# Tile 10's reciprocal moved ahead of tile 9's last column tap in a normalise, shift and blur kernel

## The diff under test

`blur(t, {k: [...]})` runs what is listed under k behind the tile's vector step k. Steps 0 and 1 are the row taps, 2, 3 and 4 the column taps. Tile 10's reciprocal goes from behind step 4 of tile 9 to behind step 3. No operation is added, removed or resized.

```diff
                 finish(9)
-                blur(9, {4: [(finish, 10)]})
+                blur(9, {3: [(finish, 10)]})
                 blur(10, {2: [(finish, 6)]})
                 blur(6, {0: [(finish, 11)]})
                 blur(11)
```

## The program it belongs to

```python
# x: (32, 384, 64, 64) f32; offset: one (dx, dy) for each of 48 positions of 8 channels
def _gn(v, G=32, eps=1e-5):
    B_, C_, H_, W_ = v.shape
    g = v.reshape(B_, G, C_ // G, H_, W_)
    m = jnp.mean(g, axis=(2, 3, 4), keepdims=True)
    s = jnp.var(g, axis=(2, 3, 4), keepdims=True)
    return ((g - m) / jnp.sqrt(s + eps)).reshape(v.shape)
...
# _L0_conv_ref(inp, offset):
off_round = jax.lax.stop_gradient(jnp.round(offset))
out = _displace(inp, off_round.astype(jnp.int32))      # whole shift, zeros come in
frac = offset - off_round
...
kern = jnp.exp(-(dx * dx + dy * dy) / (2.0 * SIGMA ** 2))   # 3x3 for each position
kern = kern / jnp.sum(kern, axis=(1, 2), keepdims=True)
...
out = jax.lax.conv_general_dilated(out, kern, ..., feature_group_count=C)
...
x = x + _L0_conv_ref(_gn(x), L0_conv_offset)
```

## Where the time went without the edit

| what | before |
|---|---|
| time, median of 3 runs | 152.81 us (152.64 to 152.94) |
| time of the profiled execution | 152.79 us |
| its span, slowest core (core 1) | 150.9 us |
| spans of the 8 cores | 149.6 to 150.9 us |
| core 0: last column tap ends, span | 135.94 us, 150.0 us |
| core 1: last column tap ends, span | 137.71 us, 150.9 us |
| DVE busy | 114.7 us (76%) |
| ACT busy | 87.8 us (58%) |
| PE busy | 51.1 us (34%) |
| DMA queue q1, share of 16 engines | 95.5%, 50.37 MB |

### Its profile

The page is one execution under the profiler, slowest core; times in us unless marked ns, Lnnn a source line. Parts: engine busy times, 40 slices in busy tenths (PEclk is TensorE's granted clock), DMA queues, the critical chain, the costliest instruction groups (busy, mean ns, idle before and its releaser), DMA issues.

```text
span 150.9 us, 961 instructions; the slowest of 8 cores (149.6 to 150.9 us)
## 1 busy us (share of the span) xinstructions
PE 51.1 (34%) x274; PEld 33.4 (22%) x274; DVE 114.7 (76%) x195; ACT 87.8 (58%) x76; POOL 0.2 (0%) x4
## 2 busy tenths in 40 slices
PE   0000003200420240699998026999542520000000
PEld 0000003200420230644445025555232420000000
DVE  5003895899989989649999999999999669994000
ACT  0303970499969999699999949859900346000000
POOL 0000000000000000000000000000000000000000
PEclk9999999999999999999999655599975555555555
DMA  3999999999999999999999999999697999896986
GB/s 111 328 280 282 328 347 326 343 343 343 330 352 347 321 334 334 347 350 339 343 386 426 347 334 343 347 356 356 287 417 274 369 343 402 287 408 287 417 304 252
DMA packets 2889, 50.45 MB, mean 334 GB/s; under 512 B 321, under 2 KB 322, under 8 KB 322
## 3 DMA queue, kind: packets, MB, share of 16 engines
q1 hardware_dynamic: 2880, 50.37, 95.5%
q10 hardware_dynamic: 2, 0.00, 0.0%
HBM read 25.21 MB, written 25.17 MB: 334 GB/s over the span
## 4 chain that ended last, share of the span: by engine, by line
DVE 50%; DMA 26%; issue 7%; ACT 3%; PE 3%; SPq 2%; DVEq 0%
DMA tiles<-x 26%; DVE tiles L773 16%; DVE tiles L769 9%; DVE pieces L653 6%; DVE work L746 6%; DVE work L752 5%; ACT work L490 2%; SPq L325 2%; DVE rowblur_ps L752 2%; DVE rowblur_ps L746 2%; PE nmean_ps L362 1%; PE var_ps L362 1%; PE var_ps L355 1%; DVE scale L692 1%; ACT shift L473 1%
## 5 line engine op out<-in xcount | busy, mean ns | idle before, releaser
L460 ACT ACTIVATE unread<-tiles,nmean_i 128x4096 fp8e4<-128x4096 f32 x8 | 29.6, 3705 | 0.2
L453 ACT ACTIVATE unread<-tiles 128x4096 fp8e4<-128x4096 f32 x8 | 28.8, 3606 | 0.2
L773 DVE SCALAR_TENSOR_TENSOR tiles<-work,ratio,tiles 128x1568 f32<-128x1568 f32 (+11 forms) x18 | 20.5, 1136 | 0.6
L653 DVE BATCH_NORM_STATS2 pieces<-tiles 128x6 f32<-128x512 f32 x32 | 19.5, 678 | 0.5 <-DMA tiles<-x 0.5
L773 DVE SCALAR_TENSOR_TENSOR tiles<-rowblur_ps,ratio,tiles 128x1472 f32<-128x1472 f32 (+8 forms) x11 | 17.6, 1611 | 0.1
L362 PE MATMUL nmean_ps<-nmean_i,mask 128*64 128x1 f32 x100 | 8.2, 223 | 25.7 <-issue 25.7
L490 ACT ACTIVATE work<-tiles,shift,scale 128x1024 f32<-128x1024 f32 (+4 forms) x15 | 16.6, 1125 | 0.4
L746 DVE SCALAR_TENSOR_TENSOR work<-work,ratio 128x1568 f32<-128x1568 f32 (+5 forms) x9 | 10.4, 1160 | 4.7 <-ACT work L490 4.3
L362 PEld LDWEIGHTS nmean_ps<-nmean_i,mask 128*64 128x64 f32 x100 | 7.6, 182 | 26.6 <-issue 26.5
L399 PE MATMUL rowblur_ps<-work,diagonal 128*128 128x512 f32 (+1 forms) x24 | 13.2, 635 | 0.4 <-DVE tiles L773 0.4
L401 PE MATMUL rowblur_ps<-work,diagonal 128*128 128x504 f32 (+1 forms) x24 | 12.3, 596 | 0.0
(11 more groups left out here) (50 smaller groups left out, 51.9 us busy)
## 6 DMA issues: line engine op xcount, KB each, us to landing
tiles<-x SPq DMA_DIRECT2D x11, 2048.0 KB, 39.7
out<-tiles SPq DMA_DIRECT2D x4, 4096.0 KB, 14.3
out<-tiles SPq DMA_DIRECT2D x4, 2048.0 KB, 11.8
tiles<-x SPq DMA_DIRECT2D x1, 2088.0 KB, 10.5
work<-plan_row ACTq DMA_DIRECT2D x1, 0.6 KB
```

Of the source, the lines that this page charges most:

```text
L453: nc.scalar.activation(unread[:], tiles[:, slot(t), :], ACT.Identity, scale=-1.0 / HW, accum_out=nmean_i[:, t:t + 1], saturate=False).then ...
L460: nc.scalar.activation(unread[:], tiles[:, slot(t), :], ACT.Square, bias=nmean_i[:, t:t + 1], accum_out=m2_i[:, t:t + 1], saturate=False). ...
L653: nc.vector.bn_stats(pieces[:, i, :], pieces_of(t)[:, i, :]).then_inc(pieces_done, 1)
L773: ins = nc.vector.scalar_tensor_tensor(y, b, ratio[:, (tap + 1) // 2, 2 * t + 1:2 * t + 2], y, ALU.mult, ALU.add)
```

## Measured

Run time stayed within half a per cent, up by 0.48%.

| | before | after |
|---|---|---|
| time, median of 7 runs each | 152.81 us | 153.53 us (153.27 to 153.67) |
| ratio of the times | 1 | 1.0048, 95% interval 1.0032 to 1.0063 |
| span of the slowest core | 150.9 us | 151.7 us |
| spans of the 8 cores | 149.6 to 150.9 us | 149.5 to 151.7 us |

A loss of about 0.7 us where a gain of 0.4 was forecast. The profiled execution of the changed kernel took 153.56 us. First the profile page of the changed kernel: its head, the engines' line and the line of the data queue.

A forecast was written before the change was run, and what follows sets the result against it. The prediction took a chain between VectorE and ScalarE to bound the core where the change acts. Of 0.49 us gained, about 0.4 was to stay: 152.81 - 0.4 = 152.4 us, range 152.1 to 152.8 us.

The forecast's parts named there:

- That tile 10's reciprocal waited only for its place: On VectorE, tile 10's root was ready some 2 us before its reciprocal, which waited only behind tile 9's last tap.
- 0.5 us would come off VectorE's path: Tile 9's last tap, 0.48 us and 0.02 us of gap, leaves the path to ScalarE; later work moves ahead 0.49 us.
- That the tap would be absorbed by ScalarE's work: Tile 9's last tap runs while ScalarE works, ending some 0.08 us later; the remaining idle time, about 0.7 us, absorbs this.
- The DMA engines are nearly empty when VectorE ends, so no backlog should hold it: At the last store: DMA share 0.32, then 0.01, when VectorE ends, so no backlog holds that store.
- Most of the gain to stay, about 0.4 of 0.49 us: At the kernel's end: all cores move by the same amount, so about 0.4 of 0.49 us reaches the time.
- The strongest way to a slower kernel: Earlier stores meet more traffic; the last takes 14.1 us, not 13.2 us: 153.2 us. Slower by over 0.2%: chance 0.05.
- The price of 0.9 us: Added for the last store taking core 0's 14.1 us, not core 1's 13.2 us: 152.81 - 0.49 + 0.9 = 153.2 us.
- Its chance of 0.05: Chance given to the changed kernel being slower by over 0.2%.

## Review

### Why the prediction was wrong: the end is set by the DMA engines, not by VectorE

- **That tile 10's reciprocal waited only for its place, and that 0.5 us would come off VectorE's path: right.** The hole before tile 10's row tap went from 1.21 to 0.77 us, and the time from the first store's issue to the last one's from 74.35 to 73.85 us, on all cores alike.
- **That the tap would be absorbed by ScalarE's work: right.** It ran from 120.46 to 120.94 us while tile 10's shift and copy ran, and nothing waited for it.
- **"The DMA engines are nearly empty when VectorE ends, so no backlog should hold it": this is the step that failed.** It rested on the DMA share of two half microseconds, 0.32 and 0.01, in which few or no packets started; the engines were still busy with packets started earlier. In the kernel before, core 1's VectorE ended at 137.71 us, its 16 DMA engines were through with the store of tiles 9 and 10 between 137.83 and 138.66 us, and the last store's first packet started at 138.58 us. A pause of 0.75 us was taken for slack. With the last 2.6 us of VectorE's work left out, the kernel before gained nothing (ratio 1.0001, 0.9978 to 1.0024, on a chip where it takes 154.64 us), and the changed one lost 0.31% against the kernel before: the wait for the last store was 16.3 us, beside 13.6 us in a kernel with all its taps on the same chip, so it grew by all that VectorE saved. The 95.5% of the data queue in the profile of before had said this over the whole span.
- **"Most of the gain to stay, about 0.4 of 0.49 us": wrong, 0.72 us were lost (ratio 1.0048); on a second chip the ratio was 1.0035 (1.0018 to 1.0051).** In the profile of before, core 0's taps had ended 1.77 us ahead of core 1's and its span was only 0.9 us shorter. That was read as shared bandwidth that a common shift would not touch. It was a sign that the end doesn't follow the issue.
- **The strongest way to a slower kernel was named as the last store taking 14.1 us from VectorE's end and not 13.2 us: right in kind, too small in size.** On core 1 the taps ended at 137.54 us and the span at 151.7 us, 14.2 us. The price of 0.9 us would leave a loss of 0.4 us; the measured loss of 0.72 us asks for a price of 1.2 us. "More traffic" was the reason given; the packet records show lost pauses and lagging engines. Its chance of 0.05 was too low.

The main cause of the measured outcome: the DMA engines set the end. From the moment the first of them is through with the store of tile 5, the last two stores (tiles 9 and 10, then tiles 6 and 11) keep them busy to the end, and an issue 0.5 us earlier removes the pause between stores, not work. The packet records of a second chip, where both kernels were run, give this as means of the 8 cores. The stretch up to the last packet took 24.43 us in the kernel before and 24.85 us in the changed one. Three things make it up:

- The pauses ahead of the two stores, from the first engine that is through with the store before to the first packet of the next, shrank from 1.04 and 0.92 us to 0.46 and 0.53 us, 0.97 us less.
- The packets grew to match. Engine time of the two stores (all packet lengths over 16 engines) went from 11.18 + 11.11 us to 11.64 + 11.50 us, 0.85 us more. These two alone leave a gain of next to nothing.
- Engines that were behind stayed behind. At the end of tile 5's store the last engine was 1.59 us behind the first before the change and 1.57 us after it. One store later it was 0.86 us before and 1.38 us after, and at the end of the last store 0.46 and 1.09 us, 0.63 us more. A lagging engine works on through a pause while the others are idle, so with shorter pauses it catches up less.

The sum of these, 0.5 us, is a little over the 0.42 us measured, as the engine that is first isn't the same one each time. The loss sits where an engine lags: in the changed kernel's profile there, the five cores with a last lag of 1.3 to 1.7 us took 25.2 us for the stretch, and the other three, with 0.4 us, took 24.2 us, no more than the 24.4 us of before. As the slowest core sets the time, it grew by more than the mean.

That the loss hangs on when the work and the stores come and not on the order of the instructions is shown by one run. With the reciprocal in its new place and an added 0.48 us operation, of no other use, ahead of tile 10's row tap, the last store went out 0.39 us later than in the changed kernel. The time was that of before: 152.77 us, ratio 1.0006 (0.9991 to 1.0021), beside 1.0035 for the changed kernel and 1.0000 for the kernel before run again on the same chip. The pauses were back at 0.98 and 0.86 us, the last lag at 0.54 us. With the operation ahead of tile 11 instead, only the last store's pause came back (0.95 us beside 0.50 us), and the ratio was 1.0029 (1.0013 to 1.0045), not clear of the changed kernel's. During the last store no compute engine of the core is busy, so the longer packets and the lag of that store can't come from compute running beside it. For the store of tiles 9 and 10 no run rules this out. That the missed catching up makes the loss is read from the packet records of these runs; no run moved an engine's lag by itself.

Open: how the 0.3 to 0.5% splits between the two stores. Holding back only the issue of the store of tiles 9 and 10, by 0.3 us, was expected to cure the loss and didn't: the ratio was 1.0030 (1.0015 to 1.0045). That store's pause grew to 0.72 us and the last one's shrank to 0.36 us. Also open is why the first packets of a store are quick after a pause; no run isolated it.

### What to carry to other kernels

Where a queue is busy nearly all the time, as at 95.5% here, a short pause between two of its transfers is no slack. Before pricing a gain ahead of a store, shift the store in thought and ask which DMA engine would end sooner, or leave out the last compute once and see whether the end moves. A DMA share near 0 in a short window says that no packet started in it, not that the engines were idle. Read the end over all cores: where compute ends earlier on one core and its span follows only in part, as with 1.77 and 0.9 us here, the end may be bound by transfers. In this kernel finishing compute earlier was worth nothing and cost 0.3 to 0.5%. Time would have to come from fewer bytes or from an earlier start of the transfers as a whole, which no run here tried.

### What the runs showed of the hardware

**A store that follows a pause starts faster.** A store of two tiles, 4 MB, is 128 packets of 32.8 KB. The pause is the time from the first DMA engine that is through with the store before to the first packet of this one. The first 32 took 1.24 us each where the pause was about 1 us, 1.39 us at 0.46 us and 1.48 us at 0.02 us; in all kernels half or more of those behind them took 1.47 us or longer. Sixteen engines at 1.22 us a packet are 430 GB/s, at 1.49 us 352 GB/s. The Trainium skill, page "DMA: Bandwidth & Descriptors", section "Specifications", gives 435 GB/s as the ceiling of the fabric and about 358 GB/s as the HBM's limit for each core; the trace agrees, as the two levels of these packets lie just under those figures. That a burst after a pause runs at the first level before the second binds is a conjecture from the two, and no run here shows it apart. A pause isn't the only place of short packets: the last 16 of the kernel before on core 1, with no pause ahead of them, took 1.21 to 1.22 us.

**In the changed kernel, which cores lag goes with a late fetch of instructions.** In each core one packet of 16 KB is fetched on the instruction queue q8 between 95 and 121 us (in one core of the other runs there was a second one, at 81 us). In the two profiles of the changed kernel, the 9 cores that fetched it after 112 us ended with a lag (from the first engine to be through with the last store to the last one) of 1.1 to 1.7 us, the 7 that did so before 106 us with 0.4 to 0.7 us. The stretch from the first engine's end of tile 5's store to the last packet took 25.2 us in the late ones and 24.2 us in the early ones on the second chip, against 24.4 us before the change. The DMA view of core 1 of the changed kernel there, a late one, from 108 to 118 us:

```profile
q1 hardware_dynamic: 111, 3.64, 96.8%
q8 instruction: 1, 0.02, 1.0%
```

One per cent of 10 us and 16 engines is 1.6 us of one engine. Core 3, an early one, had its fetch between 90 and 108 us:

```profile
q1 hardware_dynamic: 405, 6.10, 95.2%
q8 instruction: 1, 0.02, 0.4%
```

The spans of the same profile show the two groups (cores 0, 2 and 3 are the early ones; core 5, late, had compute start early):

```profile
core 0: 149.3 us, clock 0.830
core 1: 151.3 us, clock 0.821
core 2: 150.1 us, clock 0.832
core 3: 149.5 us, clock 0.829
core 4: 151.1 us, clock 0.830
core 5: 149.9 us, clock 0.821
core 6: 150.4 us, clock 0.825
core 7: 151.2 us, clock 0.827
```

The Trainium skill, page "DMA: Bandwidth & Descriptors", section "Queues, rings and completion order", says that a DMA engine takes its queues in turn, a packet at a time. By that rule a fetch costs its engine data time; the trace agrees in so far as the fetch took 0.9 to 1.8 us on the records. In the kernel before, run again on the second chip, all 8 cores fetched late and none ended with a lag over 0.7 us, which fits the longer pauses there. This is a correlation over the cores of the traces, and it is less clean in the other kernels: in the changed kernel with the operation added ahead of tile 11, a core that fetched at 114.5 us ended with a lag of 0.44 us, and with it ahead of tile 10, on the chip where the kernel before takes 154.64 us, a core that fetched at 97.7 us ended with 1.2 us. No run moved the fetch, and the records don't name the engine.
